# Values of the last eight key tiles of an attention made in two halves of eight heads, the second halves moved to the end of its last block

## The diff under test

The values of chunks 23 and 24 (eight tiles of 128 keys) are projected in two groups each, of 256 columns (eight heads), instead of one of 512. The first halves stand where the whole groups stood or near it, the second halves at the end of the list, in steps five to seven of the last block. `groups_at` and `RING` follow, so that block 7 takes the work of 15 whole groups instead of 17 and block 8 that of 10 instead of 8. Chunks 23 and 24 are split fewer groups ahead. In block 7 the values of its last chunk come before its last two keys. The last block waits for its second halves only ahead of its third group of heads. Three weights of the gated linear attention are loaded once chunk 23 is through, the others once all groups are.

```diff
--- before.py
+++ after.py
@@ -62,8 +62,8 @@
         (4, 0): (0, 4), (4, 1): (1, 4), (4, 2): (2, 4), (4, 3): (3, 4),
         (5, 0): (1, 1), (5, 1): (5, 1), (5, 2): (9, 1), (5, 3): (0, 4),
         (6, 0): (7, 2), (6, 1): (2, 1), (6, 2): (6, 2), (6, 3): (1, 4),
-        (7, 0): (3, 1), (7, 1): (2, 4), (7, 2): (7, 1), (7, 3): (0, 1),
-        (8, 0): (3, 1), (8, 1): (5, 1), (8, 2): (0, 1), (8, 3): (2, 1)}
+        (7, 0): (3, 1), (7, 1): (7, 1), (7, 2): (2, 4), (7, 3): (0, 4),
+        (8, 0): (1, 1), (8, 1): (3, 1), (8, 2): (0, 1), (8, 3): (2, 1)}
 
 
 def width_of(c):
@@ -73,7 +73,17 @@
 
 def parts_of(c):
 
-    return G + (KB0 if c == 0 else KB) // P
+
+    return G + (KB0 if c == 0 else KB) // P * halves_of(c)
+
+
+def halves_of(c):
+    return 2 if c >= NB - 2 else 1
+
+
+def tile_in_chunk(c, k):
+
+    return (k - G) % (KB // P), (k - G) // (KB // P)
 
 
 def chunks_of(s):
@@ -122,10 +132,10 @@
 for _s in range(1, BLOCKS - 1):
     _a, _b, _c = chunks_of(_s)
     GROUPS += [(_a, k) for k in range(8)] + [(_b, k) for k in (0, 1, 4, 5, 6)] + [(_c, 0), (_b, 7)]\
-        + [(_c, 1), (_b, 2), (_b, 3)] + [(_c, k) for k in (2, 4, 5, 6, 7, 3)]
+        + [(_c, 1), (_b, 2), (_b, 3)] + [(_c, k) for k in ((2, 4, 5, 6, 7, 3) if _s < BLOCKS - 2 else (4, 5, 6, 7, 2, 3))]
 _a, _b = chunks_of(BLOCKS - 1)
-GROUPS += [(_a, k) for k in (0, 1, 4, 5, 6, 7)] + [(_b, k) for k in (0, 1, 4, 5, 6, 7)]\
-    + [(_a, 2), (_b, 2), (_a, 3), (_b, 3)]
+GROUPS += [(_a, k) for k in (0, 4, 5, 6, 7)] + [(_b, 0), (_b, 4), (_a, 1), (_b, 5), (_b, 1), (_b, 6), (_b, 7), (_a, 2), (_b, 2),
+                                               (_a, 3), (_b, 3)] + [(c, k) for c in (_a, _b) for k in (8, 9, 10, 11)]
 PLACE = {g: n for n, g in enumerate(GROUPS)}
 ALL_GROUPS = len(GROUPS)
 
@@ -139,7 +149,8 @@
 for _c in range(2, NB):
     for _k in range(CC):
         _late = block_of(_c) < BLOCKS - 1 and _c == chunks_of(block_of(_c))[-1]
-        SPLITS.setdefault(first_group(_c) - ((4, 3, 2, 2) if _late else (5, 4, 3, 3))[_k], []).append((_c, _k))
+        _ahead = (3, 3, 2, 2) if _c == NB - 2 else (3, 2, 1, 1) if _c == NB - 1 else (4, 3, 2, 2) if _late else (5, 4, 3, 3)
+        SPLITS.setdefault(first_group(_c) - _ahead[_k], []).append((_c, _k))
 
 
 def groups_through(c):
@@ -151,8 +162,10 @@
     return max(PLACE[(c, g)] for c in chunks_of(s)) + 1
 
 
-def groups_for_values(s):
-    return max(PLACE[(c, k)] for c in chunks_of(s) for k in range(G, parts_of(c))) + 1
+def groups_for_values(s, g):
+
+    return max(PLACE[(c, k)] for c in chunks_of(s) for k in range(G, parts_of(c))
+               if tile_in_chunk(c, k)[1] <= g // (G // halves_of(c))) + 1
 
 
 def groups_at(p):
@@ -163,8 +176,8 @@
     if s < BLOCKS - 2:
         return 29 + 24 * (s - 1) + 3 * q
     if s == BLOCKS - 2:
-        return 173 + (0, 3, 6, 8, 10, 12, 14, 16)[q]
-    return 190 + (0, 2, 4, 5, 6, 7, 8, 8)[q]
+        return 173 + (0, 2, 5, 7, 9, 11, 14, 16)[q]
+    return 191 + (0, 2, 4, 5, 6, 8, 11, 14)[q]
 
 
 def piece_of(c, g):
@@ -437,14 +450,20 @@
                                  w[e].rearrange("(c p) i -> p c i", p=P))\
                       .then_inc(expert_landed[e % EXPERT_SLOTS], 16)
 
+            def load_gla(where, what):
+                sp.dma_start(where[:, :, :], what.rearrange("(c p) n -> p c n", p=P)).then_inc(gla_landed, 16)
+
+            sp.wait_ge(projected, groups_through(NB - 2))
+            for where, what in ((w_gq, g_wq), (w_gk, g_wk), (w_gg, g_wg)):
+                load_gla(where, what)
             sp.wait_ge(projected, ALL_GROUPS)
             for where, what in ((bv_b, bv), (bo_b, bo), (bkg2_b, g_bkg2), (bg_b, g_bg), (ids_sb, expert_ids)):
                 sp.dma_start(where[:, :], what.partition_broadcast(P)).then_inc(tail_landed, 16)
             for where, what in ((w_kg1[:, :, :], g_wkg1), (w_kg2[:, :], g_wkg2), (upper_sb[:, :], upper),
                                 (gate_sb[:, :, :], gateT)):
                 sp.dma_start(where, what).then_inc(tail_landed, 16)
-            for where, what in ((w_gv, g_wv), (w_gg, g_wg), (w_go, g_wo), (w_gq, g_wq), (w_gk, g_wk)):
-                sp.dma_start(where[:, :, :], what.rearrange("(c p) n -> p c n", p=P)).then_inc(gla_landed, 16)
+            for where, what in ((w_gv, g_wv), (w_go, g_wo)):
+                load_gla(where, what)
             sp.wait_ge(applied, BLOCKS * G)
             for e in range(EXPERT_SLOTS):
                 load_expert(e)
@@ -477,8 +496,10 @@
                                               start=(m == 0), stop=(m == 11))
                     else:
                         a, b = ((hi, wv_hi), (hi, wv_lo), (lo, wv_hi))[m % 3]
-                        keys = a[:, cc, (k - G) * P:(k - G + 1) * P]
-                        mm = nc.tensor.matmul(to[:, :], keys, b[:, cc, :], start=(m == 0), stop=(m == 11))
+                        tile, part = tile_in_chunk(c, k)
+                        w = C // halves_of(c)
+                        mm = nc.tensor.matmul(to[:, 0:w], a[:, cc, tile * P:(tile + 1) * P],
+                                              b[:, cc, part * w:(part + 1) * w], start=(m == 0), stop=(m == 11))
                 if half == 1:
                     mm.then_inc(projected, 1)
 
@@ -524,9 +545,11 @@
                 s, g = n // G, n % G
                 first = tiles_before(chunks_of(s)[0])
                 if n % G == 0:
-                    pe.wait_ge(kept, groups_for_values(s))
+                    pe.wait_ge(kept, groups_for_values(s, 0))
                     if s >= 1:
                         pe.wait_ge(folded, s)
+                if g == G // 2 and s == BLOCKS - 1:
+                    pe.wait_ge(kept, groups_for_values(s, g))
                 a, b = halves[0], halves[-1] + 1
                 slot = g % 2 + a
                 to = bank["o"][:, g * T + 2 * Q * a:g * T + 2 * Q * b].rearrange("p (n q) -> p n q", q=2 * Q)
@@ -778,11 +801,13 @@
                     nc.scalar.activation(k_ring[:, piece_of(c, k), KB - w:KB], ps_group[n % 2][:, 0:w], ACT.Identity,
                                          bias=bk_c[:, k:k + 1]).then_inc(kept, 1)
                 else:
-                    tile = tiles_before(c) + k - G
+                    at, part = tile_in_chunk(c, k)
+                    tile = tiles_before(c) + at
+                    w = C // halves_of(c)
                     if tile >= V_SLOTS:
                         act.wait_ge(applied, G * (block_of_tile(tile - V_SLOTS) + 1))
-                    nc.scalar.activation(v_ring[:, tile % V_SLOTS, :], ps_group[n % 2][:, :], ACT.Copy)\
-                      .then_inc(kept, 1)
+                    nc.scalar.activation(v_ring[:, tile % V_SLOTS, part * w:(part + 1) * w], ps_group[n % 2][:, 0:w],
+                                         ACT.Copy).then_inc(kept, 1)
 
             def evict_and_split(n):
```

## What the kernel has to compute

```python
k = (cond @ wk.T + bk).reshape(B, L, H, D).transpose(0, 2, 1, 3)   # cond 12544 x 512
v = (cond @ wv.T + bv).reshape(B, L, H, D).transpose(0, 2, 1, 3)
scores = jnp.einsum('bhnd,bhld->bhnl', q, k) * inv_sqrt_d + mask[:, None]
attn = jax.nn.softmax(scores, axis=-1)
o = jnp.einsum('bhnl,bhld->bhnd', attn, v)
...
x = x + _L0_xattn_ref(_layernorm(x), ctx_2048, mask, ...)
x = x + _L0_attn_ref(_layernorm(x), ...)     # gated linear attention
x = x + _L0_ffn_ref(_layernorm(x), ...)      # experts
```

## Baseline

| | |
|---|---|
| time, median of 3 | 942.17 us (942.05 to 944.19) |
| profiled execution | 945.17 us, its span 943.5 us |
| TensorE (PE) busy | 908.8 us, 96% of the span |
| VectorE (DVE) busy | 680.1 us, 72% |
| ScalarE (ACT) busy | 588.6 us, 62% |
| GpSimd (POOL) busy | 370.9 us, 39% |
| block 7, from its first scores to those of block 8 | 676.0 to 751.1 us |
| mean granted clock of TensorE | 0.984 |

### Its profile

One profiled execution on the slowest core, in us unless ns is written; L12 is line 12 of the kernel. 1 busy time (PEld: TensorE's weight loads), 2 busy tenths in 40 slices (PEclk: granted clock), 3 DMA queues, 4 the chain that ended last, 5 costly groups with the idle time before them and its releaser, 6 DMA issues. The chain is left out here.

```text
span 943.5 us, 27514 instructions
## 1 busy us (share of the span) xinstructions
PE 908.8 (96%) x10789; PEld 645.3 (68%) x10791; DVE 680.1 (72%) x1665; ACT 588.6 (62%) x1556; POOL 370.9 (39%) x1021
## 2 busy tenths in 40 slices
PE   4999999999999999999999999999999998798998
PEld 3777677777777777777777777777776665455886
DVE  6567576667666766676667666766679988756995
ACT  4466676666566666665666566656667766443874
POOL 3234432443244324432443244324433332201797
PEclk9999999999999999999999999999999998699999
DMA  8311211111111111111111111111111101692691
GB/s 224 100 46 47 35 47 46 55 27 47 47 55 27 47 46 55 27 47 46 55 27 46 47 55 26 47 46 55 27 46 46 25 3 40 218 357 81 222 357 35
DMA packets 85650, 69.18 MB, mean 73 GB/s; under 512 B 55424, under 2 KB 75792, under 8 KB 82064
## 3 DMA queue, kind: packets, MB, share of 16 engines
q1 hardware_dynamic: 85136, 67.41, 24.1%
q10 hardware_dynamic: 384, 0.00, 0.0%
HBM read 67.14 MB, written 0.26 MB: 71 GB/s over the span
## 5 line engine op out<-in xcount | busy, mean ns | idle before, releaser
L802 ACT ACTIVATE prob<-prob,neg_max 128x384 f32<-128x384 f32 (+2 forms) x576 | 329.7, 576 | 42.1 <-DVE neg_max L1070 41.9
L1050 DVE CUSTOM_DVE_ANT_0 prob<-bank_s,mask_sb,neg_max 128x384 f32<-128x384 f32 (+2 forms) x288 | 155.8, 579 | 176.0 <-PE bank_t L507 164.0
L1062 DVE STREAM_TRANSPOSE probT<-prob 128x1536 f32<-128x1536 f32 (+3 forms) x145 | 234.4, 1616 | 0.7 <-ACT prob L802 0.7
L973 POOL COPY nm_raw<-nm_raw 64x4 f32<-64x4 f32 x144 | 26.3, 183 | 342.0 <-issue 307.6
L1050 DVE CUSTOM_DVE_ANT_0 prob<-bank_t,mask_sb,neg_max 128x384 f32<-128x384 f32 (+2 forms) x288 | 155.2, 577 | 0.0
L934 POOL TENSOR_TENSOR c_lo<-raw,c_hi 128x512 fp32r<-128x512 f32 (+1 forms) x96 | 123.1, 1293 | 76.5 <-ACT c_hi L768 76.5
L978 POOL COPY nm_raw<-nm_raw 32x8 f32<-32x8 f32 x576 | 105.4, 183 | 33.5
L507 PE MATMUL bank_s<-k_ring,q_sb 32*32 32x384 f32 (+1 forms) x2048 | 111.3, 484 | 5.7 <-DVE nm_raw L1050 5.7
L507 PE MATMUL bank_t<-k_ring,q_sb 32*32 32x384 f32 (+1 forms) x2048 | 113.5, 485 | 0.0
L802 ACT ACTIVATION_READ_ACCUMULATOR prob<-prob,neg_max 128x1 f32 x576 | 109.2, 190 | 0.0
L536 PEld LDWEIGHTS bank_o<-probT,v_ring 128*32 128x32 f32 x3200 | 86.2, 112 | 21.4 <-issue 20.5
(11 more groups left out here) (238 smaller groups left out, 1561.4 us busy)
## 6 DMA issues: line engine op xcount, KB each, us to landing
raw<-in_ctx_rest SPq DMA_DIRECT2D x24, 1024.0 KB, 4.9
expert<-in_wg SPq DMA_DIRECT2D x16, 512.0 KB, 5.4
expert<-in_wu SPq DMA_DIRECT2D x16, 512.0 KB, 6.4
expert<-in_wd SPq DMA_DIRECT2D x16, 512.0 KB, 8.4
mask_sb<-in_mask SPq DMA_DIRECT2D x112, 48.0 KB, 2.3
wk_nat<-in_wkT SPq DMA_DIRECT2D x4, 256.0 KB, 5.6
wv_nat<-in_wvT SPq DMA_DIRECT2D x1, 1024.0 KB, 10.0
wq_nat<-in_wq SPq DMA_DIRECT2D x4, 256.0 KB, 8.8
```

Source lines behind the costliest of these rows:

```text
L802: nc.scalar.activation(held, held, ACT.Exp, bias=neg_max[s % 2][:, n:n + 1], scale=-1.0, accum_out=row_sum[s % 2][:, n:n + 1]).then_inc(pr ...
L973: nc.gpsimd.tensor_copy(held[0:2 * Q, 1, heads], held[2 * Q:P, 0, heads]).then_inc(quarter_moved, 1)
L1050: nc.vector.tensor_tensor_reduce(out=prob[u % PROB_SLOTS][:, r, 0:w], in0=ps_head[r][:, 0:w], in1=mask_sb[:, t, 0:w], scale=-1.0, scalar=n ...
L1062: nc.vector.transpose(probT[:, pair_slot(p), a:b, 0:tiles_of(s), Q * (u % 2):Q * (u % 2 + 1)], prob[u % PROB_SLOTS][:, a:b, 0:cols_of(s)] ...
```

## Forecast, written ahead of the run

TensorE and VectorE were taken to limit the last two blocks in turn. Block seven 4.5, last block 2 and clock 1.5, less 1 for starts and late splits, gave 7 us: 935.2 us, range 931 to 940.

## On the chip

New time over old: 1.0045, so close to no change.

The changed kernel takes 947.51 us (median of 8, 945.87 to 951.54) against 942.99 us (median of 8) for the kernel before: ratio 1.0045, 95% interval 1.0029 to 1.0061. It is slower by 4.5 us. The profiled execution took 948.22 us, its span 946.5 us.

The account below looks back on a forecast made before the run.

Parts of the forecast that it names:

- keys split only one to three groups ahead ... I take 1 us off: Eight more group starts, weight loads and short key splits can leave TensorE waiting for GpSimd: 1 us off the gain.
- The saving in block 7: Block seven loses two groups, 2 x 2.94 = 5.9 us of TensorE time, of which 4.5 us was counted as gain.
- a discount of 1.4 us: Block seven: 5.9 us counted as only 4.5, since later steps come down to VectorE's 4.07 us a unit.
- The saving of 2 us in the last block: Last block: 61 us before, maybe 59 after; first two steps lose a half group each, later ones hold 1.5 at most.
- The clock staying up: TensorE's clock stays up longer in the last block and the reductions behind it, worth perhaps 1.5 us.
- these 3.37 us: VectorE cannot go below 3.37 us for a unit of 256 columns.
- The weights loaded earlier: Later layers' weights, half loaded earlier and half at the same clock time, should not bind.
- The strongest way to a slower kernel: Clock falls, half groups stretch steps five and six, last values come late, late splits stall block seven: 946 us; slower 0.07.

## Review

### Why the prediction was wrong

The prediction was 935.2 us, 7 us faster; measured were 947.5 against 943.0 us, 4.5 us slower. Of the 12.3 us between forecast and measurement 4.7 are one stall of TensorE; the other 7.6 are gains that did not come, as without the stall the kernel took 942.8 us.

**The main cause: the last chunk of keys, chunk 24, was split too late, and TensorE stood still for it.** The change lets two of the chunk's four slices be split only after the group right ahead of the chunk's first one. ScalarE must evict that group and make the high parts, then GpSimd takes 2.50 us for two subtractions, and all this lies between two neighbouring groups of TensorE. In the changed kernel the chain reads (timelines of ScalarE and GpSimd):

```profile
734.41 0.37 ACT L809 ACTIVATE v_ring<-bank_k 128x256 f32<-128x256 f32 x1
734.68 1.14 ACT L791 ACTIVATE c_hi<-raw 128x512 fp32r<-128x512 f32 x2
735.38 2.50 POOL L959 TENSOR_TENSOR c_lo<-raw,c_hi 128x512 fp32r<-128x512 f32 x2 [0.63 <-ACT c_hi L791]
```

and TensorE's next group starts at 738.03, 3.35 us late. In the kernel before, GpSimd had the last two low parts at 731.67 + 2.54 = 734.2 us, and the group that reads them started at 740.75:

```profile
731.67 2.54 POOL L934 TENSOR_TENSOR c_lo<-raw,c_hi 128x512 fp32r<-128x512 f32 x2 [0.80 <-ACT c_hi L768]
```

That margin of 6.5 us was used up. With the split put back five to three groups ahead and all else of the change kept, the kernel took 942.84 us; with the late split alone in the kernel before, 949.22 instead of 943.35 us. So the late split by itself brings a loss of this size (5.9 us there), and without it there is none.

**The step that failed: "keys split only one to three groups ahead ... I take 1 us off".** The mechanism was named, and its size was wrong by a factor of about five (947.5 - 942.8 = 4.7 us), even if the whole 1 us, which was to cover the half-width groups too, is set against it. It has two terms: the wait itself, 3.35 us, and the clock. The prediction saw the granted clock only in the last block, as something to gain; here the idle time of the change brought the clock down to 0.50 in the stretch behind it, so that the group of twelve took 12 x 0.43 instead of 12 x 0.23 us, 2.4 us more. With 15 matmuls on unused data in the wait, the clock stayed at 1.00 and VectorE's next unit (four heads by 32 queries) came 6.29 instead of 9.03 us behind the one before it, 2.7 us less; by the medians the kernel gained 1.7 us (947.5 to 945.8), with intervals that overlap. The Trainium skill ("TensorE: Matmul & The Clock Gate", Part 1) says that the gate on TensorE's clock goes by how busy the engine has been recently. By that rule both halves of the stall are one cause, and the traces agree: 0.67 us of work in 4 us, then a clock of 0.50; filled with other work, 1.00. The same page gives 426.7 ns from start to start for 512 columns while the array is cold; the trace has 0.43 us.

**The saving in block 7: right in kind, too large by more than half.** The prediction counted 4.5 us for two groups taken out. In the changed kernel with chunk 24 split early again, the units of block 7 came 2.7 us earlier by its step 2 and 2.5 us at its end, of which 0.7 was there at its first unit, so about 2 us. Behind that, in steps 4 to 7, VectorE takes units 4.07 us apart (at 720.4, 724.5, 728.5, 732.6 and again at 738.4, 742.4, 746.5, 750.6 us) with one wait of 1.73 us, where TensorE had a product with the values and two half-width groups ahead of the scores. The kernel before loses as much there, in two places (waits of 0.57 and 1.07 us), so the group less shortens nothing in these steps. The prediction had VectorE's pace and used it for a discount of 1.4 us; it was to be 4.

**The saving of 2 us in the last block: not there.** The prediction gave it 61 us before and perhaps 59 after. With chunk 24 split early the last block, dated by its units, instead gave back 1.5 us of what it had been handed (2.5 early at its start, 1.0 at its end). That leaves 0.3 us of block 7's gain in the traces and 0.5 us in the medians (943.35 to 942.84). In its first two steps, which lose a half group each, nothing was gained: the three units behind the first come 4.2, 3.5 and 3.8 us apart in the changed kernel as in the one before. The first comes 0.6 us later, as VectorE waits 1.9 instead of 1.3 us for GpSimd. With chunk 24 split early, a further 1.7 us went at the second unit of step 1: VectorE waited 1.71 us for the product with the values that it had to add. The 96 matmuls of that product took 4.50 us, against 2.83 in the changed kernel, since the clock had fallen to 0.68 in 764 to 768 us. The row that shows the wait (timeline of VectorE, chunk 24 split early):

```profile
767.63 0.69 DVE L1119 TENSOR_TENSOR acc<-acc,bank_o 128x512 f32<-128x512 f32 x1 [1.71 <-PE bank_o L559]
```

**The clock staying up: right for step five, and worth less than forecast.** In step five of the last block the clock was 1.00 instead of 0.69, as forecast. The kernel before lost 2.09 us of VectorE's time there to one slow group, and this came back (2.2 us between two units). The rows, in the kernel before and in the changed one with chunk 24 split early:

```profile
797.21 0.48 DVE L1050 CUSTOM_DVE_ANT_0 prob<-bank_s,mask_sb,neg_max 128x256 f32<-128x256 f32 x1 [2.09 <-PE bank_t L507]
```

```profile
799.52 0.48 DVE L1075 CUSTOM_DVE_ANT_0 prob<-bank_s,mask_sb,neg_max 128x256 f32<-128x256 f32 x1 [1.17 <-PE bank_t L528]
```

So three half groups between two scores made VectorE wait 1.17 us in their turn. The clock also fell in other places: in the changed kernel it was 0.69 in 780 to 784 us, and a unit of step three came 0.8 us late there. The rest of the block goes at 3.37 us a unit, with TensorE full or partly idle. With five sixths of the second halves' matmuls left out, 9.6 us of TensorE's time, the kernel took 942.92 us, against 942.84 with all of them.

The prediction took these 3.37 us for what VectorE needs. But they hold a wait of 0.39 us in each unit, for GpSimd's exchange of the extrema between quarters of partitions; VectorE itself works about 3.0 us. The kernel before has the same (0.38 us), and no run here made the exchange faster.

```profile
809.54 0.18 DVE L1095 TENSOR_REDUCE neg_max<-nm_raw 128x4 f32<-128x16 f32 x1 [0.39 <-POOL nm_raw L1003]
```

**The weights loaded earlier** did not bind: from the last unit's reduction to the end of the span the profiles show 129.6 us before (943.5 - 813.92) and 128.5 us after (946.5 - 818.02). The difference is no gain of the earlier loads: the kernel before with only the split made late, which loads its weights as before, has 128.6 us too (946.6 - 818.03).

**The strongest way to a slower kernel** in the prediction, 946 us, came close to the 947.5 us measured. Of its parts, the late splits stalling TensorE in block 7 is what happened; the clock falling in steps five and six, which with late last values was to cost the rest, did not. So the time was near for one of its three reasons.

### What to carry to other kernels

When a change makes a producer's lead shorter, write out the chain that now lies between the last point where it may start and its consumer (here an eviction, two casts and two subtractions of 1.25 us each) and hold it against the time between these points; "one group ahead" is no lead when the group is followed at once by its reader. Price a stall of TensorE twice, once as idle time and once by the lower clock of what follows. And work taken from one engine is worth only the time until the next engine sets the pace: count the waits of that next engine in the stretch first. They bound the gain, and it can be far smaller: from the first unit of block 7 to its end VectorE's waits over 0.4 us came to 8.9 us before, and to 7.5 us with two groups taken out and chunk 24 split early.

### What the runs showed of the hardware

Behind a single idle stretch of 3.35 us, and of 3.88 us in a second kernel, the next group of matmuls ran at half clock (0.43 instead of 0.23 us for a 128x512 matmul), and it did not happen where 15 bf16 matmuls filled the same time. But a fall of the clock was also seen behind waits of 0.43 and 0.83 us between sparse matmuls (0.68 in 764 to 768 us with chunk 24 split early), while the changed kernel had the same two waits, 0.41 and 0.83 us, and 1.00 behind them; what decides there is left open. The clock also differs between executions of one kernel, and the time with it: the changed kernel took 945.87 us at a mean granted clock of 0.992, 948.22 at 0.989 and 951.54 at 0.987.

Two groups of half width cost little more than one: their matmuls start 0.12 us apart against 0.23 us for 512 columns, with as many weight loads each.
